# An attention and expert block on eight cores: wide input preparation, two head buffers, another order of the expert products, statistics from PSUM

## The diff under test

- Input preparation: the four kinds of input (q, k, v, qx) of the next tile are prepared together. The scaled copy is one VectorE product in step 1 with a broadcast table; one rounding chain over all four kinds follows in step 2; in step 3 VectorE writes the product with the factors as fp32 (`xw`), ScalarE copies it to fp16 (the high part), and VectorE subtracts (the low part). `xp` has two buffers. The first tile keeps its own route. The transposition of the next tile's normalised input is moved from step 2 to step 1.
- Key heads: `bn_stats` of block 0 reads the projection's PSUM bank; ScalarE's eviction of that bank waits for these reads.
- `cat` has two buffers; ScalarE scales both halves earlier in step 0.
- Expert band: VectorE zeroes it and ten small DMAs write the rows of ones, in place of two masks on GpSimd. `ident16` and `tri` are made earlier.
- `UP_AT` and `DOWN_AT`: up products one place earlier, down products mostly one place later; tanh of the place "mid" comes earlier in ScalarE's order.

```diff
-UP_AT = {(0, "mid"): (0,), (1, "early"): (1,), (1, "mid"): (2,), (1, "late"): (3,), (2, "early"): (4,), (2, "mid"): (5,),
-         (3, "early"): (6,)}
-DOWN_AT = {(1, "early"): (0,), (1, "mid"): (1,), (1, "late"): (2,), (2, "early"): (3,), (2, "mid"): (4,), (3, "early"): (5,),
-           (3, "end"): (6,)}
+UP_AT = {(0, "early"): (0,), (0, "mid"): (1,), (1, "early"): (2,), (1, "mid"): (3,), (1, "late"): (4,), (2, "early"): (5,),
+         (2, "mid"): (6,)}
+DOWN_AT = {(1, "mid"): (0,), (1, "late"): (1,), (2, "early"): (2,), (2, "mid"): (3,), (3, "early"): (4, 5), (3, "end"): (6,)}
...
-        xp = sb("xp", [P, 4, 2, KC, P], F16)
+        xp = sb("xp", [P, 2, 4, 2, KC, P], F16)
+        xw = sb("xw", [P, 4, KC, P])
-        cat = sb("cat", [P, 8, P], BF16)
+        cat = sb("cat", [P, 2, 8, P], BF16)
...   SyncE: the band
-            sp.wait_ge(band_made, 1)
+            sp.wait_ge(pad_zeroed, 4)
+            for e in range(NE):
+                sp.dma_start(expert_rows[e:e + 1, I * e:I * e + I], ones_row[0:1, :]).then_inc(band_made, 16)
+            sp.wait_ge(band_made, 16 * NE)
...   ScalarE
                 def evac_raw(blk):
-                    act.wait_ge(proj_done, by(16, t, 4 * j + blk + 1))
+                    if blk == 0:
+                        act.wait_ge(keys_seen, by(4, t, j + 1))
+                    else:
+                        act.wait_ge(proj_done, by(16, t, 4 * j + blk + 1))
...   scale_cat
-                    t3, j3 = back(t, j, 3)
-                    act.wait_ge(quant_step, by(20, t3, 5 * j3 + 5))
+                    t4, j4 = back(t, j, 4)
+                    act.wait_ge(quant_step, by(20, t4, 5 * j4 + 5))
...
-                if has(t + 1) and j == 2:
+                if has(t + 1) and j == (2 if t < 0 else 1):
                     act.wait_ge(z_transposed, by(1, t + 1, 1))
-                    act.wait_ge(xx_step, by(8, t, 1))
+                    if t == 0:
+                        act.wait_ge(xx_step, 1)
                     act.wait_ge(xqkv_step, by(8, t, 1))
...
-                if j == 0:
+                if ffn(t - 2) and j == 0:
                     scale_cat(0)
+                    scale_cat(1)
...
+                if has(t) and has(t + 1) and j == 3:
+                    act.wait_ge(xqkv_step, by(8, t + 1, 7))
+                    act.wait_ge(proj_done, by(16, t - 1, 16))
+                    act.activation(xp[:, (t + 1) % 2, :, 0, :, :], xw[:, :, :, :], ACT.Copy).then_inc(high_ready, 1)
+                tanh("mid")
+                if j == 0 and not ffn(t - 2):
+                    scale_cat(0)
+                    scale_cat(1)
...   VectorE
-                    dve.wait_ge(raw_ready, by(12, t, 3 * j + blk + 1))
                     if blk == 0:
+                        dve.wait_ge(proj_done, by(16, t, 4 * j + 1))
                         dve.wait_ge(rstd_step, by(44, t2, 11 * j2 + 11))
-                    for h in range(4 * blk, 4 * blk + 4):
-                        last = dve.bn_stats(stats[:, b, h, :], raw[:, b, h, :])
+                    else:
+                        dve.wait_ge(raw_ready, by(12, t, 3 * j + blk + 1))
+                    for i in range(4):
+                        h = 4 * blk + i
+                        src = bank[P_BANK[0]][:, P * i:P * i + P] if blk == 0 else raw[:, b, h, :]
+                        last = dve.bn_stats(stats[:, b, h, :], src)
+                    if blk == 0:
+                        last.then_inc(keys_seen, 1)
...
                 if has(t) and has(t + 1) and j == 2:
...
-                        xqkv_step, t + 1, xs[:, 0:3].rearrange(whole), xm[:, 0:3].rearrange(whole),
-                        xq[:, 0:3].rearrange(whole), 8, 1, nothing)
+                        xqkv_step, t + 1, xs[:, :].rearrange(whole), xm[:, :].rearrange(whole),
+                        xq[:, :].rearrange(whole), 8, 1, nothing)
...
-                    yhi, ylo = split_input(xqkv_step, t + 1, (TQ, TK, TV))
+                    def yhi():
+                        dve.wait_ge(xqkv_step, by(8, t + 1, 6))
+                        dve.tensor_tensor(xw[:, :, :, :].rearrange(by_kind), xq[:, :, :, :].rearrange(by_kind),
+                                          in_factor[:, :, :].rearrange("p a c -> p (a c)").unsqueeze(2).broadcast_to([P, 8, P]),
+                                          ALU.mult).then_inc(xqkv_step, 1)
+
+                    def ylo():
+                        dve.wait_ge(high_ready, by(1, t, 1))
+                        for ty in (TK, TQ, TV, TX):
+                            last = dve.tensor_tensor(xp[:, (t + 1) % 2, ty, 1, :, :], xw[:, ty, :, :],
+                                                     xp[:, (t + 1) % 2, ty, 0, :, :], ALU.subtract)
+                        last.then_inc(xqkv_step, 1)
...   at the end of step 1's order, after xlo
+                if has(t) and has(t + 1) and j == 1:
+                    dve.wait_ge(zT_ready, by(1, t + 1, 1))
+                    dve.tensor_tensor(xs[:, :, :, :], zT[:, :, :].unsqueeze(1).broadcast_to([P, 4, KC, P]),
+                                      inv_in[:, :].rearrange("p (a c) -> p a c", c=KC).unsqueeze(3).broadcast_to([P, 4, KC, P]),
+                                      ALU.mult).then_inc(xqkv_step, 1)
...   TensorE
-                if has(t + 1) and j == 2:
+                if has(t + 1) and j == (2 if t < 0 else 1):
                     pe.wait_ge(ln1_step, by(3, t + 1, 3))
```

More of the change, by code:

```diff
@@ L103, in bass_xattn_moe @@
         expert_rows = sb("expert_rows", [P, 2 * NU * P], BF16)
+        ones_row = sb("ones_row", [1, I], BF16)
         tri = sb("tri", [P, E, E])
@@ L213, in bass_xattn_moe @@
         spread_done, up_done, down_done = sem("spread_done"), sem("up_done"), sem("down_done")
+        high_ready = sem("high_ready")
+        keys_seen = sem("keys_seen")
         zT_ready, condT_ready, raw_ready, v_ready = sem("zT_ready"), sem("condT_ready"), sem("raw_ready"), sem("v_ready")
@@ L400, in _ @@
             identity(ident)
[L403 to L409, removed]
             def setup_later(t, j):
@@ L432, in setup_later @@
                 if (t, j) == (0, 0):
-                    expert_band()
-                if (t, j) == (1, 0):
-                    pool.wait_ge(ln1_pow, by(2, t + 1, 2))
                     identity(ident16)
-                if (t, j) == (1, 2):
+                if (t, j) == (0, 1):
                     made(pool.memset(tri[:, :, :], 1.0))
-                    pool.wait_ge(p_ready, by(4, t, j))
                     made(pool.affine_select(out=tri[:, :, :], in_=tri[:, :, :], compare_op=ALU.is_ge, fill=0.0, base=-1,
@@ L593, in scale_cat @@
                     act.wait_ge(pv_done, by(4, t2, j2 + 1))
-                    t3, j3 = back(t, j, 3)
-                    act.wait_ge(quant_step, by(20, t3, 5 * j3 + 5))
+                    t4, j4 = back(t, j, 4)
+                    act.wait_ge(quant_step, by(20, t4, 5 * j4 + 5))
                     for i in range(4):
                         lc = 4 * half + i
-                        last = act.activation(cat[:, lc, :].rearrange("p (b s) -> p b s", b=2), value_head(lc), ACT.Copy,
+                        last = act.activation(cat[:, j2 % 2, lc, :].rearrange("p (b s) -> p b s", b=2), value_head(lc), ACT.Copy,
                                               scale=inv_smooth[:, 8 * j2 + lc:8 * j2 + lc + 1])
@@ L676, in step @@
                     spread_out(2)
-                tanh("mid")
                 if ffn(t - 2) and not last_tile(t - 2) and j == 0:
@@ L689, in step @@
                     spread_out(3)
-                scale_cat(1)
+                if j > 0:
+                    scale_cat(1)
                 if has(t, j):
@@ L704, in _ @@
         def _(dve):
-            dve.memset(expert_rows[0:32, :], 1.0).then_inc(pad_zeroed, 1)
+            dve.memset(expert_rows[0:32, :], 0.0).then_inc(pad_zeroed, 1)
+            dve.memset(ones_row[:, :], 1.0).then_inc(pad_zeroed, 1)
             dve.memset(w_up[:, :, :, FI:256 * NU], 0.0).then_inc(pad_zeroed, 1)
@@ L754, in hi @@
                     dve.wait_ge(s, by(8, t, k + 6))
[L755 to L758, removed]
                     for ty in tys:
                         for c in range(KC):
-                            last = dve.tensor_scalar(xp[:, ty, 0, c, :], xq[:, ty, c, :], in_factor[:, ty, c:c + 1], None,
+                            last = dve.tensor_scalar(xp[:, 0, ty, 0, c, :], xq[:, ty, c, :], in_factor[:, ty, c:c + 1], None,
                                                      ALU.mult)
@@ L768, in lo @@
                         for c in range(KC):
-                            last = dve.scalar_tensor_tensor(xp[:, ty, 1, c, :], xq[:, ty, c, :], in_factor[:, ty, c:c + 1],
-                                                            xp[:, ty, 0, c, :], ALU.mult, ALU.subtract)
+                            last = dve.scalar_tensor_tensor(xp[:, 0, ty, 1, c, :], xq[:, ty, c, :], in_factor[:, ty, c:c + 1],
```

(43 more changed lines are left out.)

## The computation

```python
x = x + xattn(layernorm(x), ctx)        # ln; q, k, v, qx from fp8-rounded inputs; kx, vx from ctx
x = x + moe(layernorm(x))

def _div_clamp_fp8(x, scale):
    y = jnp.clip(x.astype(jnp.float32) / scale, -448, 448)
    return _fp8_roundtrip(y.astype(jnp.bfloat16).astype(jnp.float32))

def _fp8_linear_pertensor(x, wq, w_scale, in_scale):      # in_scale: one value per channel
    xq = _div_clamp_fp8(x, in_scale)
    return jnp.einsum('bsi,oi->bso', xq * in_scale, wq) * w_scale

# attention: 64 sequences of 64 tokens, width 256, 16 query heads and 8 key heads of 128
# q, k, qx, kx are normalised per head, softmax over 64 keys, then
catq = _div_clamp_fp8(concat(core, xout), proj_smooth)
o = einsum(catq, wproj) * (proj_in_scale * proj_w_scale)

# experts: 8 experts of 176, the top 2 by gate, and a shared one of 352
y_all = einsum(silu(x @ w1) * (x @ w3), w2); y = sum of the chosen, weighted, + shared
```

## The kernel as it stood

| | before |
|---|---|
| median of 3 | 297.21 us (297.16 to 298.62) |
| profiled execution, slowest core | span 297.3 us |
| the 8 cores' spans | 292.9 to 297.3 us |
| TensorE matmul busy | 252.1 us (85%) |
| VectorE busy | 228.4 us (77%) |
| ScalarE busy | 171.2 us (58%) |
| GpSimd busy | 164.4 us (55%) |
| granted TensorE clock, mean of that core | 0.977 |

### Its profile

One profiled execution on the slowest core, in us unless ns is written; L12 is line 12 of the kernel. 1 busy time (PEld: TensorE's weight loads), 2 busy tenths in 40 slices (PEclk: granted clock), 3 DMA queues, 4 the chain that ended last, 5 costly groups with the idle time before them and its releaser, 6 DMA issues.

```text
span 297.3 us, 6283 instructions; the slowest of 8 cores (292.9 to 297.3 us)
## 1 busy us (share of the span) xinstructions
PE 252.1 (85%) x2071; PEld 183.9 (62%) x2071; DVE 228.4 (77%) x737; ACT 171.2 (58%) x406; POOL 164.4 (55%) x335
## 2 busy tenths in 40 slices
PE   2376788797679779979899989898899989999996
PEld 1034354464546546758577756577477758998995
DVE  6868579999889789897577999995566877776341
ACT  2126479579497666685556765957246776531320
POOL 6439977679368483928437184909237290332031
PEclk9997999999999897999999999999799999999999
DMA  5999999940000400000000001000000000000000
GB/s 82 171 194 234 288 299 226 250 90 2 0 2 2 103 0 0 2 1 2 0 3 0 20 1 37 0 2 2 1 2 0 20 18 2 2 2 2 0 20 18
DMA packets 6576, 15.63 MB, mean 53 GB/s; under 512 B 1104, under 2 KB 3248, under 8 KB 6416
## 3 DMA queue, kind: packets, MB, share of 16 engines
q0 software_dynamic: 2304, 5.24, 11.5%
q1 hardware_dynamic: 4240, 9.98, 11.0%
HBM read 19.60 MB, written 0.52 MB: 68 GB/s over the span
## 4 chain that ended last, share of the span: by engine, by line
PE 45%; DVE 21%; POOL 16%; issue 9%; ACT 7%; DMA 1%; POOLq 0%; SPq 0%; DVEq 0%; ACTq 0%
PE bank L1238 13%; PE bank L1191 7%; PE bank L1250 7%; DVE stats L823 4%; PE bank L1200 4%; PE bank L1163 4%; PE bank L1319 3%; PE bank L1212 3%; POOL raw L507 3%; POOL rstd L500 2%; POOL rstd L501 2%; ACT qkT L560 2%; ACT raw L695 2%; DVE raw L833 2%; DVE xp L769 2%
## 5 line engine op out<-in xcount | busy, mean ns | idle before, releaser
L1200 PE MATMUL bank<-w_attn,xp 128*128 128x512 f16 x192 | 54.4, 412 | 9.8 <-DVE xp L769 9.7
L465 POOL TENSOR_TENSOR act_ff<-gu,combs 128x256 f32<-128x256 f32 x28 | 21.1, 755 | 69.0 <-DVE gu L866 57.5
L1238 PE MATMUL bank<-xnT,w_up 128*128 128x128 f32 x448 | 55.2, 277 | 0.0
L1238 PEld LDWEIGHTS bank<-xnT,w_up 128*128 128x128 f32 x448 | 52.3, 192 | 1.3
L823 DVE BATCH_NORM_STATS2 stats<-raw 128x6 f32<-128x128 f32 x192 | 41.1, 279 | 10.0 <-ACT raw L568 9.7
L1163 PEld LDWEIGHTS bank<-ident,raw 128*128 128x128 f32 x192 | 23.7, 148 | 29.8 <-ACT raw L695 11.9
L1163 PE MATMUL bank<-ident,raw 128*128 128x128 f32 x192 | 31.6, 290 | 12.0 <-ACT raw L695 7.1
L598 ACT ACTIVATE cat<-bank,inv_smooth 128x128 bf16<-128x128 f32 x128 | 36.0, 376 | 9.3 <-PE bank L1212 8.1
L568 ACT ACTIVATE raw<-bank 128x512 f32<-128x512 f32 x48 | 29.5, 614 | 19.2 <-PE bank L1200 9.8
L560 ACT ACTIVATE qkT<-bank,vec,ln_scale 128x512 f32<-128x512 f32 x48 | 38.4, 801 | 0.7 <-PE bank L1163 0.6
L1200 PEld LDWEIGHTS bank<-w_attn,xp 128*128 128x128 f16 x192 | 18.2, 104 | 27.9 <-issue 14.2
(11 more groups left out here) (130 smaller groups left out, 453.4 us busy)
## 6 DMA issues: line engine op xcount, KB each, us to landing
w_attn<-in_w_blocks POOLq DMA_DIRECT2D x12, 256.0 KB, 11.9
w_kv<-in_kv_blocks SPq DMA_DIRECT2D x4, 512.0 KB, 9.5
w_proj<-in_proj_blocks POOLq DMA_DIRECT2D x4, 512.0 KB, 14.3
w_up<-in_w1T SPq DMA_DIRECT2D x1, 1760.0 KB, 15.3
w_up<-in_w3T SPq DMA_DIRECT2D x1, 1760.0 KB, 24.1
w_down<-in_w SPq DMA_DIRECT2D x1, 1664.0 KB, 29.3
xin<-in_x SPq DMA_DIRECT2D x4, 128.0 KB, 5.6
cin<-in_cond SPq DMA_DIRECT2D x4, 128.0 KB, 5.4
```

What stands on the lines that cost most here:

```text
L1200: last = nc.tensor.matmul(dst, xp[:, ty, part, c, :], w_attn[:, i, c, :], start=(c == 0 and part == 0), stop=(c == KC - 1 and part == 1))
L1238: last = nc.tensor.matmul(dst, w_up[:, w, c, at:at + P], xnT[:, fu % 2, c, :], start=(c == 0), stop=(c == KC - 1))
```

## Measured

Change in run time: +10.2%.

| | before | after |
|---|---|---|
| median | 297.5 us (297.16 to 298.62) | 327.93 us (327.72 to 327.93) |
| ratio after to before | | 1.102, 95% interval 1.100 to 1.105 |
| span of the profiled core | 297.3 us | 325.7 us |
| TensorE busy, and its idle time (span less busy) | 252.1, 45.2 us | 259.7, 66.0 us |
| VectorE busy | 228.4 us | 224.7 us |

What follows compares the result with a forecast made beforehand. The prediction took VectorE's order of work to set the pace from 43 to 242 us. Some 4 us from VectorE's savings plus 2 us from other edits, less about 1 us, gave 292.0 us, range 285.5 to 298.5 us.

Steps and rivals of the forecast that it cites:

- The predicted gain of one eviction: Key heads' statistics: they lose one eviction of 0.6 us in front of them; VectorE waited 9.7 us for those evictions.
- a gain of 2 us: Sum: earlier statistics, the second head buffer and the earlier expert products together give 2 us.
- the loss: Last term of the sum: a loss of about 1 us, set against gains of some 4 us and 2 us.
- strongest counter-case: Key bank evicted after VectorE's read: hold-ups of about 1 us over 12 steps, 300 us; slower had chance 0.17.
- room for savings: Stretches from 43 to 242 us: VectorE's order sets the pace, TensorE idles about 22 us; the change removes VectorE work.
- about 12 us of VectorE's work: Input preparation: 4 us less per tile over three tiles; about half reaches TensorE where VectorE paces, some 4 us.
- the 5 us net: Whole sum: some 4 us from VectorE's work, 2 us from earlier statistics, head buffer and expert products, about 1 us lost.
- The low parts: TensorE's 9.7 us wait for low parts: 5.1 us is the unchanged first tile's; only 1 to 2 us returns.

## Afterwards

### Why the prediction was wrong

**The main cause.** The change makes ScalarE's eviction of the first projection bank wait until VectorE has read it, and the projections have two banks. TensorE's third projection of each step needs that bank. With the key statistics read from ScalarE's copy again, and all else of the change kept, the kernel took 288.3 us; with the PSUM reads it took 327.9 us: the part costs 39.6 us. Put alone into the kernel before, it made 342.7 us of 298.0, in a single execution. In the trace TensorE waits for that eviction in all 16 steps, 30.6 us together and 4.4 us at most.

**How the 39.6 us are made up.** Compare the profiled cores of the whole change with and without the PSUM reads: TensorE's idle time is 66.0 against 37.5 us (+28.5) and its busy time for the same matmuls 259.7 against 249.1 us (+10.6). The two make up the 39.1 us between the spans. Most of the second term goes with the clock: the core's mean granted clock was 0.958 against 0.982. Added up over stretches of 1 us, TensorE was at half clock for about 27 us against 10 us, which by estimate makes 7 of the 10.6 us; the rest was not traced further. With the PSUM reads alone in the kernel before, the clock fell to 0.50 about 1 us before the end of a stop of 3.1 us and stayed there for 5.7 us after it. The Trainium skill, in "TensorE: Matmul & The Clock Gate", section "HAM oscillation — how this bites in real kernels", describes a kernel whose TensorE is throttled again in each wait for a transfer, so that the matmuls behind it start at the lower clock. The traces show this behind several of the waits for the bank, but not behind each: in the whole change the clock stayed at 1.00 after waits of 2.5 and 2.6 us in the last tile.

**The predicted gain of one eviction.** The prediction said that the statistics would lose an eviction of 0.6 us in front of them, and counted that as part of a gain of 2 us. VectorE's wait for evictions had been 9.7 us before; it became 23.7 us. The 0.6 us bought nothing, because VectorE did not stand ready when the projection ended: it was idle only 0.2 us in all in front of its 64 reads of the bank. In the step traced it was still working on the second norm and on the rounding of the attention output.

**The step that failed.** The term of the sum that failed is the loss, put at about 1 us for the whole kernel; the held bank alone measured 39.6 us. The prediction named the right mechanism only as its strongest counter-case: a key bank that VectorE reads late stops TensorE. There it charged about 1 us in 12 steps, set the outcome at 300 us (its own terms, 297.2 less 6 gained and 12 lost, give 303) and gave slower a chance of 0.17. The price was too low in both places. The wait averaged 30.6 / 16 = 1.9 us in every step, and what followed from the waits, the lower clock, was not priced. The evidence lay in the trace before. VectorE was busy 31.7 of 33 us in the stretch from 43 to 76 us, which the prediction read only as room for savings. An engine as busy as that runs late, and the place of the read in its order decides when it gets to the bank. One move showed the second: with the key statistics as the first thing in VectorE's step the kernel took 302.0 us, 25.9 us less.

**Bank or queue.** With ScalarE evicting first, VectorE reading the same bank behind it and TensorE waiting for both, the kernel took 315.4 us in a single execution. So 27.1 of the 39.6 us stay with the held bank alone. The other 12.5 us are open between two things that went away together: the hold on ScalarE's in-order queue, and the copy of 0.6 us between VectorE's reads and the release of the bank in each step. The Trainium skill says in "PSUM — Partial Sum Buffer", section "PSUM bank collisions raise a hardware error", that two engines must not access one bank and quadrant at once, two reads included. No run here shows such a collision; by that rule the two reads of the key bank have to stand one behind the other, as they do in each variant here in which both engines read it.

**The rest of the change.** It was predicted to save about 12 us of VectorE's work, of which 4 us would reach TensorE. Without the PSUM reads VectorE's input preparation fell from 42.5 to about 32 us, a saving of 10.5 us. VectorE's busy time fell only by 6.2 us (228.4 to 222.2): the five roundings of the attention output rose from 46.6 to 48.9 us and its normalisation of the heads from 19.8 to 21.3 us. The time fell by 9.6 us, more than the 5 us net that was forecast. TensorE's idle time fell by 7.7 us, and its busy time by 3.0 us. The estimate of the work was close. The forecast of what it brings was too low, and by which term is not shown: which of the wide preparation, the second head buffer, the band and the order of the expert products gave the 9.6 us was not separated. One part of the change worked against it: the ten small transfers of the band go out one after another from 96.2 us on, their copies came in at 107.74 us, and the third tile's first projection, behind which TensorE then stands, waited 2.7 us until 108.09 us. The low parts would have held it until 107.64 us anyway, so the cost here is at most 0.5 us.

**The low parts.** It was said that 1 to 2 us of TensorE's wait for the low parts of the next tile's input would return, although they now wait for ScalarE's copy. This failed too. The waits of the three later tiles, before, and without the PSUM reads after:

```profile
PE bank L1200 <- DVE xp L769: 4.6, 3, 2.0
```

```profile
PE bank L1212 <- DVE xp L913: 3.2, 2, 1.9
PE bank L1212 <- DMA expert_rows<-expert_rows: 2.7, 1, 2.7
```

Only two of the three projections are in the 3.2 us. The third is the one put down to the band, whose low parts were done only 0.1 us before the band came in. Together it is 5.9 us in place of 4.6, and the whole change with the PSUM reads has 5.7 us in three waits. So nothing returned.

### What to carry to other kernels

A buffer between two engines is held until its last reader is through, and how late that reader comes is read from its order and its load, not only from the speed of the read. Before a busy in-order engine is made the one that frees a scarce bank, look at what stands ahead of the read in that engine's order, in the step before too, and count the wait once per step of the loop. The copy of 0.6 us that seemed superfluous was what let TensorE run ahead of VectorE; had it been counted as a buffer, its removal would have been priced at 16 waits. Look also at what a trace puts a wait down to: a wait that seems to have become shorter may stand under another name in the next line. A change made of several edits is best priced edit by edit: one lost 39.6 us here and hid the 9.6 us that the others gained.

### What the runs showed of the hardware

Statistics of 128 x 128 fp32 took 280 ns from PSUM and 279 ns from SBUF, so the source made no difference to the instruction. Repeated stops of TensorE cost a second time through the clock: with the PSUM reads alone the mean granted clock of the slowest core was 0.915 and the 2071 matmuls took 271.2 us, where the kernel before needed 252.1 us at 0.977. In one stop of 3.1 us the clock fell about 1 us before its end, and it was 0.50 for some 6 us after it, though TensorE was busy without a break. After two stops of 2.5 and 2.6 us in the whole change it stayed at 1.00.
